# Recurrent weights prepared one block a turn in a gate bank, and LSTM streams with their PSUM banks exchanged

**Profile.** The page is one execution under the profiler, slowest core; times in us unless marked ns, Lnnn a source line. Parts: engine busy times, 40 slices in busy tenths (PEclk is TensorE's granted clock), DMA queues, the critical chain, the costliest instruction groups (busy, mean ns, idle before and its releaser), DMA issues. The chain is left out here.

```text
span 551.3 us, 9302 instructions
## 1 busy us (share of the span) xinstructions
PE 513.7 (93%) x2884; PEld 417.4 (76%) x2884; DVE 412.4 (75%) x949; ACT 379.0 (69%) x796; POOL 298.3 (54%) x395
## 2 busy tenths in 40 slices
PE   5999999699999899999999988899999999999994
PEld 4888888477777889988877866577777777777773
DVE  1466668877878777676767686688888888888886
ACT  1678777566775667567556545787878888888783
POOL 1245556763233332233536365458878888887755
PEclk9999999889999999999999998899999999999998
DMA  5511200000000000000000000001111111211001
GB/s 155 152 58 40 58 20 0 21 0 1 0 1 0 2 1 1 0 2 1 0 2 0 21 0 19 20 22 38 40 40 38 40 39 51 63 42 39 20 21 57
DMA packets 29951, 15.54 MB, mean 28 GB/s; under 512 B 944, under 2 KB 29904, under 8 KB 29904
## 3 DMA queue, kind: packets, MB, share of 16 engines
q1 hardware_dynamic: 29408, 14.62, 9.1%
q10 hardware_dynamic: 496, 0.34, 0.3%
HBM read 10.76 MB, written 4.19 MB: 27 GB/s over the span
## 5 line engine op out<-in xcount | busy, mean ns | idle before, releaser
L589 ACT ACTIVATE late<-bank,gate_bias 128x512 f32<-128x512 f32 (+1 forms) x252 | 144.2, 639 | 31.4 <-PE bank L943 29.2
L474 POOL TENSOR_TENSOR seq_lo<-late,seq_hi 128x512 fp32r<-128x512 f32 (+1 forms) x36 | 44.6, 1240 | 104.3 <-DVE seq_hi L745 104.3
L889 PE MATMUL bank<-seq_hi,wih_hi 128*128 128x512 f32 (+1 forms) x252 | 96.0, 381 | 1.7 <-ACT late L589 1.5
L894 PE MATMUL bank<-seq_lo,wih_hi 128*128 128x512 f32 (+1 forms) x252 | 94.6, 375 | 2.5 <-POOL seq_lo L500 2.5
L648 ACT ACTIVATE late<-late,neg_max 128x128 f32<-128x128 f32 x256 | 81.3, 391 | 21.4 <-DVE neg_max L832 21.3
L890 PE MATMUL bank<-seq_hi,wih_lo 128*128 128x512 f32 (+1 forms) x252 | 94.2, 374 | 0.0
L595 ACT ACTIVATE late<-late 128x512 f32<-128x512 f32 (+1 forms) x72 | 41.9, 582 | 67.1 <-DVE late L731 38.5
L474 POOL TENSOR_TENSOR state_lo<-late,state_hi 128x512 fp32r<-128x512 f32 (+1 forms) x36 | 44.1, 1225 | 67.8 <-DVE state_hi L745 67.8
L740 DVE SCALAR_TENSOR_TENSOR late<-late 128x512 f32<-128x512 f32 (+1 forms) x72 | 53.7, 745 | 31.9 <-ACT late L595 21.5
L727 DVE SCALAR_TENSOR_TENSOR late<-late 128x512 f32<-128x512 f32 (+1 forms) x72 | 57.6, 800 | 18.5 <-ACT late L589 18.0
L1014 PE MATMUL bank<-early 128*128 128x512 f32 x128 | 66.7, 603 | 0.0
(11 more groups left out here) (94 smaller groups left out, 1022.4 us busy)
## 6 DMA issues: line engine op xcount, KB each, us to landing
early<-in_x SPq DMA_DIRECT2D x32, 256.0 KB, 2.9
out_x<-late SPq DMA_DIRECT2D x16, 256.0 KB, 2.2
early<-in_L_gnn_Wih SPq DMA_DIRECT2D x1, 768.0 KB, 5.1
early<-in_L_gnn_Whh SPq DMA_DIRECT2D x1, 768.0 KB, 6.8
early<-in_L_gnn_Wih SPq DMA_DIRECT2D x1, 256.0 KB, 3.0
wqkv<-in_L_gnn_W ACTq DMA_DIRECT2D x1, 192.0 KB, 4.9
w<-in_L_gnn_Wg ACTq DMA_DIRECT2D x1, 64.0 KB, 2.5
adj_nat<-in_adj SPq DMA_DIRECT2D x1, 64.0 KB, 2.1
```

Of the source, the lines that this page charges most:

```text
L474: nc.gpsimd.tensor_tensor(lo, shaped(state[:, s.stream], s.p), hi.bitcast(F32), ALU.subtract).then_inc(state_lo_made, 1)
L589: nc.scalar.activation(gates[:, s.stream, gate, 0:COLS[s.p]], bank[:, gates_at(s, pair) + gate, 0:COLS[s.p]], ACT.Tanh, bias=gate_bias[:, ...
L889: nc.tensor.matmul(dst, hi, x_hi, start=start, stop=False)
L894: return nc.tensor.matmul(dst, hi, x_lo, start=False, stop=stop)
```

**Starting point.**

- time, median of 3 runs: 552.85 us (551.91 to 552.87)
- time of the profiled execution: 553.04 us
- its span in the profile: 551.3 us
- TensorE busy (PE): 513.7 us, 93%
- TensorE weight loads (PEld): 417.4 us, 76%
- VectorE (DVE): 412.4 us, 75%
- ScalarE (ACT): 379.0 us, 69%
- GpSimd (POOL): 298.3 us, 54%
- mean granted TensorE clock: 0.984 of full speed

**Computes.**

```python
h = relu(einsum('ts,bsh->bth', adj, x @ Wg0 + bg0))
h = relu(einsum('ts,bsh->bth', adj, h @ Wg1 + bg1))
for p in range(1, 5):
    nw = T // p
    wins = h[:, :nw * p, :].reshape(B * nw, p, H)
    last = lstm_last(Wih[p-1], Whh[p-1], bih[p-1], bhh[p-1], wins)   # gates: x_t @ Wih.T + h @ Whh.T + bias
    h = h.at[:, arange(nw) * p + (p - 1), :].set(last.reshape(B, nw, H))
x = layernorm(x + h)
x = layernorm(x + attention(x, Wqkv, adj))      # 4 heads, scores masked where adj == 0
```

**Patch.** Blocks 1 to 6 are prepared in turns 6, 8, 10, 12, 14 and 16, one block a turn, all in bank 5 (`GATES_AT + GATE_F`). Each waits for the copy of the block before it out of that bank. In skips 2 and 3 and in the first pair of skip 4, stream 0 now has banks 0 to 3 and stream 1 banks 4 to 7. The first step of skip 2 of stream 0 waits for the last readers of the graph layers' four banks, and that of stream 1 for the last halved block.

```diff
         def gates_at(s, pair=None):
 
             alone_in_psum = s.p > 1 and (s.p < SKIPS or pair.number == 0)
-            return OTHER_GATES_AT if alone_in_psum and s.stream == 1 else GATES_AT
+            return OTHER_GATES_AT if alone_in_psum and s.stream == 0 else GATES_AT
...
-        WT_TURN = {2: [0], NG: [1], NG + 1: [2], NG + 2: [3, 4], NG + 3: [5, 6]}
-        WT_BANK = (4, AX, AX, H0, AX, H0, U)
+        WT_TURN = {2: [0], 6: [1], 8: [2], 10: [3], 12: [4], 14: [5], 16: [6]}
+        WT_BANK = (4,) + (GATES_AT + GATE_F,) * 6
...
                 at = gates_at(s, pair)
-                if s.p == 2 and s.first and s.stream == 1 and pair.number == 0:
-                    pe.wait_ge(wt_half, seen(len(WT)))
-                own_banks = s.p > 2 and not (s.p == SKIPS and pair.number == 1) or s.p == 2 and (
-                    s.stream == 1 or not s.first or pair.number >= 1)
+                if s.p == 2 and s.first and pair.number == 0:
+                    if s.stream == 0:
+                        pe.wait_ge(ax_out, seen(NG))
+                        pe.wait_ge(h0_biased, seen(NG))
+                        pe.wait_ge(u_out, seen(NG))
+                        pe.wait_ge(h1_out, seen(NG))
+                    else:
+                        pe.wait_ge(wt_half, seen(len(WT)))
+                own_banks = s.p > 1 and not (s.p == SKIPS and pair.number == 1)
                 back = 2 if own_banks else 1
...
-                if n == 0:
-                    pe.wait_ge(setup_out, 1)
-                elif WT_BANK[n] in WT_BANK[:n]:
-
-                    pe.wait_ge(wt_half, seen(max(m for m in range(n) if WT_BANK[m] == WT_BANK[n]) + 1))
-                elif WT_BANK[n] == AX:
-                    pe.wait_ge(ax_out, seen(NG))
-                elif WT_BANK[n] == H0:
-                    pe.wait_ge(h0_biased, seen(NG))
+                if n <= 1:
+                    pe.wait_ge(setup_out, n + 1)
                 else:
-                    pe.wait_ge(u_out, seen(NG))
+                    pe.wait_ge(wt_half, seen(n))
                 for gate in range(4):
                     last = nc.tensor.transpose(bank[:, WT_BANK[n], of(gate, D)],
                                                w_nat[:, of(matrix_at(n) + gate, D)], ident[:])
```

**After the run.** New time over old: 0.9945, so faster.

| | before | after |
|---|---|---|
| time, median | 552.76 us (551.90 to 552.87) | 549.54 us (549.01 to 549.98) |
| ratio, 95% interval | | 0.9945 (0.9932 to 0.9958) |
| time and span of the profiled execution | 553.04, 551.3 us | 549.36, 547.6 us |
| mean granted TensorE clock | 0.984 | 0.987 |

The change makes the kernel 3.0 us faster (0.55%, by the ratio of the means; the medians differ by 3.2 us). On another chip the same kernel took 548.89 us beside 553.03 before, a ratio of 0.9933 (0.9913 to 0.9954).

What follows compares the result with a forecast made beforehand. TensorE was taken to bound the graph turns, with the gain at the end of the layers, where it stands still. 552.85 + 2.4 - 4.3 - 0.5 gave about 550.4 us, range 548.6 to 552.7.

Steps and rivals of the forecast that it cites:

- What is added to TensorE in the full turns is paid in full: Graph turns, TensorE busy every microsecond from 70 to 90 us: five moved blocks of transposes add about 2.4 us.
- The casts and subtractions fit beside it: Full graph turns: a block's casts, about 1.5 us each, and subtractions fit, VectorE having over a third of the time free.
- 4.3 us off between the step of turn 16 and skip 2: From turn 16's LSTM step to skip 2's first product: 19.8 us falls to about 15.5, or 1.9 us net.
- 1.0 us of transposes: End of the graph layers, TensorE: 1.0 us less of transposes, one part of the 4.3 us.
- The ScalarE wait: Before skip 2: TensorE's 1.51 us standstill for gates that ScalarE reads late goes, part of the 4.3 us.
- the casts: End of the graph layers, VectorE: casts of 1.5 us no longer in the way of the cells, part of the 4.3 us.
- Half a microsecond for the clock: Around 110 us: granted clock 0.86 then 0.80 after gaps; GpSimd's chain still leaves gaps, so only 0.5 us gained.
- The strongest way to the other side: Five full turns each 0.4 us later, tail within 2.5 us of before: about 554.7 us; chance of slower 0.15.

**Why the prediction was right, and which terms were not.**

The change takes 3.0 us off (549.54 us, a ratio of 0.9945, 0.9932 to 0.9958), because the weights' casts on VectorE and subtractions on GpSimd no longer stand between the cells and states of the last turns of the graph layers. With transposes and halves moved early but casts and subtractions left late, the kernel took 553.79 us (1.0027 of before, 1.0008 to 1.0047): it paid the whole price of the change and had nothing of its gain. The prediction said 550.4 us, 548.6 to 552.7, and faster. Its frame holds, a price in the full turns and a larger gain at the end of the layers; that the sum came so near is in part luck, because the parts of that gain were wrong.

- **What is added to TensorE in the full turns is paid in full, about 2.4 us: right, slightly too large.** Five moved blocks cost 2.13 us, 0.42 to 0.43 each. The prediction took it from a row of 1.04 us for two blocks, which gives 2.6 us for five and not the 2.4 it wrote, and which includes the modelled end of the last matmul; starts are the better measure.
- **The casts and subtractions fit beside it: right.** VectorE went from 12.76 to 16.39 us of 20 and held nobody up: a turn with a block grew by the 0.43 us that its transposes took, with the casts and subtractions in it or not.
- **4.3 us off between the step of turn 16 and skip 2: right in sign, short in size.** That stretch shrank by 3.46 us (19.83 to 16.37), less than said, but the gain went on into skip 2: from the state of turn 15 to the first state of skip 2 it was 5.02 us, and 6.46 in a second trace of the change.
- **Its parts were assigned wrongly.** The prediction made the sum out of 1.0 us of transposes, the ScalarE wait, and the casts. Moving the transposes gained nothing by itself (the kernel of 553.79 us had them out of the way). The ScalarE wait was worth nothing either: with the exchange of banks alone the kernel took 552.17 us (1.0004, 0.9982 to 1.0026), and in place of the 1.5 us TensorE waited 1.6 us for ScalarE and 1.5 us for VectorE's first state in the next steps. With the weights early and the banks as before it took 547.99 us beside 548.89 for the change, so that the exchange isn't needed. What held the end was the casts and subtractions: with only the subtractions left late, 552.03 and 552.49 us, and 2.6 to 2.8 us of the gain at the end, where the whole change has 5.0 to 6.5. So 2.5 of the 4.3 us stood on terms that gave nothing, and the casts and subtractions gave more than they were counted for.
- **What the step failed to see: the two engines slow each other.** A cast that takes 0.42 us elsewhere took 1.50 beside a GpSimd instruction and ended 0.28 us behind it; the cell took 1.77 instead of 0.69. The row of 1.5 us that the prediction read as a cast's price was mostly a wait for GpSimd, and a subtraction costs the cells and states too. The Trainium skill, page SBUF — State Buffer, section "Who interferes with whom", says that VectorE and GpSimd share a pair of ports and that, for casts that use it and for VectorE instructions with two inputs from SBUF, the one that comes second waits for the other's end. The trace agrees with it for the cast and the cell (ends 0.28 and 0.53 us behind GpSimd's).
- **Half a microsecond for the clock: the wrong reason.** The low clock around 110 us cost the kernel before nothing: with the exchange alone, the granted clock was 1.00 from 107 to 114 us instead of 0.51, and the states came at the same distances. Once the casts are gone the low clock can cost, and its place decides. In both traces of the change the mean clock from 100 to 120 us is 0.91, and the gain at the end is 5.02 us in one and 6.46 in the other. In the first the low stretch lay at 107 us (0.54 from 107 to 110.5), where TensorE had no gap; in the second it lay ahead of that (0.62 from 104 to 107 us), and the slower matmuls filled a time in which TensorE stood idle for 1.95 us in the first.

The strongest way to the other side, another 0.4 us in each full turn, did not come: the turns grew by the transposes alone, and the end gave 5.0 us where that way allowed 2.5.

**What to carry to other kernels.**

When preparation work must be hidden, ask which engine's chain holds the stretch that it leaves: here the idle time of TensorE was the symptom, and the time lay in VectorE and GpSimd taking turns. A wait that ends last on one engine is worth its length only if nothing behind it is held by the same chain; with the exchange alone 1.5 us came back in the next steps. A price in a stretch where TensorE is full can be taken from start-to-start times, and an instruction's long duration should first be compared with that of its like elsewhere (0.42 and 1.50 us) before it is counted as its cost.

**What the runs showed of the hardware that was not expected.**

The granted clock fell in some executions and not in others after the same work. In the first trace of the change and in that of the kernel with the weights early and the banks as before, TensorE stood idle for 2.08 and then 1.95 or 1.92 us; the change then has this window, with matmuls of 512 columns 0.43 us apart instead of 0.23:

```profile
107.00:114.00 7.00, 7.00 (x26) 5.52 (x25) 4.01 (x5) 5.58 (x9) 2.56 (x2) 0.76 0.13 39
```

and the other kernel this one:

```profile
107.00:114.00 7.00, 7.00 (x32) 5.70 (x31) 4.03 (x7) 6.49 (x11) 2.85 (x2) 1.00 0.13 39
```

0.76 is a mix of 2.4 and 1.2 GHz, 1.00 is 2.4 GHz throughout. In the second trace of the change the matmuls were 0.43 us apart right after the first gap of 2.08 us. The same happens at the start of attention: from 330 to 350 us the mean granted clock was 0.83 before, 0.83 and 0.91 in the two traces of the change and 1.00 with the weights early and the banks as before, and between state 68 and the end this last kernel gained 2.0 us on the kernel before where the change gained 0.2 and 0.5. Between the last two states of the LSTMs 1.7 us more passed in the kernel before and with the exchange alone, whose clock was 0.83 from 330 to 340 us, than in the others (0.97 to 1.00). These two are also the ones with the transposes late, and one trace of each doesn't settle whether their lower clock is chance. On the second chip single times of the kernel before lie between 550.93 and 554.07 us, and so a difference of 1 us is settled by the distances of states within traces, not by single times.
